# Diagonal-block sums over 64 key rows, without the zero-filled copy of the values

## What was changed

The matmul of the first block reads 64 partitions of `dec` and of `c_sb` (0-63 for tile 0, 64-127 for tile 1) in place of 128 partitions of `dec` and `c_first`. The matmul of the second block stays as it was. The tile `c_first`, its zeroing on GpSimd, its two loads per batch, and the waits on them are gone.

```diff
-        c_first = sb("c_first", [P, 2, T, C, U * W])
...
-            def load_first(b):
-                r = b.k % 2
-                if b.follows(2):
-                    sp.wait_ge(*summed[1].of(b - 2))
-                for t in range(T):
-                    rows = slice(t * Q, (t + 1) * Q)
-                    sp.dma_start(c_first[rows, r, t, :, :], context(b)[rows, t, :, :]).then_inc(first_in[r], 16)
...
-            sp.wait_ge(first_zeroed, 1)
-            load_first(ZERO)
...
-                if live(m) and live(m + 1):
-                    load_first(m + 1)
...
-                    pe.wait_ge(first_in[b.k % 2], b.count(32, 32, 2))
                 for u in range(U):
                     for c in range(C):
                         at = c % 2 * HEAD
                         heads_dec = dec[:, b.k % 2, c // 2 * U + u, at:at + HEAD]
                         cols = slice(u * W, (u + 1) * W)
-                        for rows, slot, src in ((slice(0, Q), 0, c_first[:, b.k % 2, t, c, cols]),
-                                                (slice(Q, P), 1 + t, c_sb[:, r, t, c, cols])):
-                            last = mm(work_ps[rows, u, c * W:(c + 1) * W], heads_dec[:, slot * Q:(slot + 1) * Q], src,
-                                      start=True, stop=True)
+                        for rows, slot, keys_of in ((slice(0, Q), 0, slice(t * Q, (t + 1) * Q)),
+                                                    (slice(Q, P), 1 + t, slice(0, P))):
+                            last = mm(work_ps[rows, u, c * W:(c + 1) * W], heads_dec[keys_of, slot * Q:(slot + 1) * Q],
+                                      c_sb[keys_of, r, t, c, cols], start=True, stop=True)
...
-            pl.memset(c_first[:, :, :, :, :], 0.0).then_inc(first_zeroed, 1)
-            pool.wait_ge(first_zeroed, 1)
```

More of the change, by code:

```diff
@@ L234, in build_kernel @@
         keys_in = [sem(f"keys_in{r}") for r in range(RING)]
-        first_in = [sem(f"first_in{r}") for r in range(2)]
         stored = sem("stored")
@@ L238, in build_kernel @@
         scan_consts_in, weights_in = sem("scan_consts_in"), sem("weights_in")
-        pool_set, dve_set, first_zeroed = sem("pool_set"), sem("dve_set"), sem("first_zeroed")
+        pool_set, dve_set = sem("pool_set"), sem("dve_set")
         weights_split, ffn_w_set, whole_set = sem("weights_split"), sem("ffn_w_set"), sem("whole_set")
```

## The computation

```python
x = x + mlstm(layernorm(x), ctx, ctx, ...)     # 128 batches, S=256 rows, E=512, 8 heads of 64
x = x + ffn(layernorm(x), ...)                 # 512x512, fp8 operands

# mlstm, per head:
log_D = tril(cs[:, None] - cs[None, :]) + ig   # decay of key t as query s sees it
D = exp(log_D - max(log_D, -1))
C = (q @ k.T / sqrt(64)) * D                   # zero above the diagonal
h = (C / (max(abs(C.sum(-1)), exp(-max_log_D)) + eps)) @ v     # then a norm per head
```

## Baseline

| | before |
|---|---|
| device time, median of 3 runs | 283.54 us (280.29 to 284.63) |
| profiled execution, its own time | 281.26 us |
| profiled execution, span of the slowest core | 279.5 us (cores 273.3 to 279.5) |
| TensorE matmul busy | 214.3 us, 77% |
| TensorE weight load busy | 141.7 us, 51% |
| VectorE busy | 225.4 us, 81% |
| ScalarE busy | 164.8 us, 59% |
| GpSimd busy | 181.1 us, 65% |
| DMA | 52.48 MB, 188 GB/s mean |
| chain that ended last | PE 45%, DVE 27%, issue 14%, ACT 8%, DMA 4% |

### Profiler output for the unedited kernel

The page is one execution under the profiler, slowest core; times in us unless marked ns, Lnnn a source line. Parts: engine busy times, 40 slices in busy tenths (PEclk is TensorE's granted clock), DMA queues, the critical chain, the costliest instruction groups (busy, mean ns, idle before and its releaser), DMA issues.

```text
span 279.5 us, 10159 instructions; the slowest of 8 cores (273.3 to 279.5 us)
## 1 busy us (share of the span) xinstructions
PE 214.3 (77%) x3963; PEld 141.7 (51%) x3978; DVE 225.4 (81%) x554; ACT 164.8 (59%) x394; POOL 181.1 (65%) x164
## 2 busy tenths in 40 slices
PE   0069660086598789999979899987999999987385
PEld 0055420042476566667656666755666766654131
DVE  1988613999928789999898989879898999999943
ACT  1068830244077678968887795866656647645150
POOL 8360040299094698687688769759879797779700
PEclk9999997559689999999999999999999999999959
DMA  5998894696216747988858669657466536323013
GB/s 130 296 338 212 254 329 127 168 311 192 72 46 182 206 116 225 287 232 247 261 202 257 188 206 245 202 187 196 141 193 215 175 118 198 108 94 123 2 75 150
DMA packets 19179, 52.48 MB, mean 188 GB/s; under 512 B 3832, under 2 KB 6008, under 8 KB 19128
## 3 DMA queue, kind: packets, MB, share of 16 engines
q1 hardware_dynamic: 19128, 51.79, 60.5%
HBM read 41.72 MB, written 10.06 MB: 185 GB/s over the span
## 4 chain that ended last, share of the span: by engine, by line
PE 45%; DVE 27%; issue 14%; ACT 8%; DMA 4%; POOL 1%; DVEq 1%; SPq 0%; ACTq 0%; POOLq 0%
PE work L685 10%; PE y L734 7%; PE qk L651 5%; DVE bn L1160 4%; PE turn L572 3%; ACT zq L983 2%; PE work L664 2%; PE y L732 2%; DMA x_sb<-in_x 2%; PE work L698 2%; PE y L712 2%; PE turn L585 2%; DVE dec L1194 2%; PE arg L631 2%; DVE o_sb L1295 2%
## 5 line engine op out<-in xcount | busy, mean ns | idle before, releaser
L398 POOL TENSOR_TENSOR x<-x,w_out 128x512 f32<-128x512 f32 x30 | 43.0, 1434 | 2.1
L393 POOL TENSOR_TENSOR x<-x,h_r 128x512 f32<-128x512 f32 x30 | 32.4, 1080 | 18.3 <-DVE x L1245 14.5
L685 PEld LDWEIGHTS work<-c_first,dec 128*64 128x64 f32 x512 | 32.4, 137 | 11.8 <-issue 11.7
L685 PE MATMUL work<-c_first,dec 128*64 128x65 f32 x512 | 36.5, 224 | 2.3 <-DVE carry L1201 1.4
L651 PE MATMUL qk<-qT,kT 64*64 64x128 f32 (+1 forms) x1024 | 29.4, 253 | 10.2 <-DVE dec L1194 10.2
L685 PE MATMUL work<-c_sb,dec 128*64 128x65 f32 x512 | 36.8, 224 | 0.5 <-issue 0.5
L403 POOL TENSOR_TENSOR x<-x,o_sb 128x512 f32<-128x512 f32 x29 | 36.8, 1288 | 0.0
L651 PEld LDWEIGHTS qk<-qT,kT 64*64 64x64 f32 x1024 | 25.1, 136 | 16.3 <-issue 13.3
L837 ACT ACTIVATE dec<-arg 128x384 f32<-128x384 f32 x64 | 30.5, 477 | 4.8 <-PE arg L634 4.8
L685 PEld LDWEIGHTS work<-c_sb,dec 128*64 128x64 f32 x512 | 32.4, 138 | 0.6 <-issue 0.6
L1160 DVE BATCH_NORM_STATS2 bn<-x_sb 128x6 f32<-128x512 f32 x32 | 21.4, 685 | 11.9 <-issue 10.5
(11 more groups left out here) (169 smaller groups left out, 555.4 us busy)
## 6 DMA issues: line engine op xcount, KB each, us to landing
c_sb<-in_ctx SPq DMA_DIRECT2D x16, 520.0 KB, 7.3
x_sb<-in_x SPq DMA_DIRECT2D x16, 512.0 KB, 6.8
kT<-in_keys SPq DMA_DIRECT2D x16, 512.0 KB, 7.8
o_sb<-in_x SPq DMA_DIRECT2D x16, 512.0 KB, 5.4
out<-o_sb SPq DMA_DIRECT2D x15, 512.0 KB, 3.5
c_first<-in_ctx SPq DMA_DIRECT2D x32, 130.0 KB, 5.4
arg_queries<-query_parts SPq DMA_DIRECT2D x16, 144.0 KB
query_parts<-arg_queries SPq DMA_DIRECT2D x2, 576.0 KB
```

Of the source, the lines that this page charges most:

```text
L393: eng.tensor_tensor(h, h, h_r[:, t * NH:(t + 1) * NH].unsqueeze(2).broadcast_to([P, NH, DH]), ALU.mult).then_inc(h_normed[t].sem, 1)
L398: eng.tensor_tensor(h, h, w_out[:, :], ALU.mult).then_inc(h_scaled[t].sem, 1)
L685: last = mm(work_ps[rows, u, c * W:(c + 1) * W], heads_dec[:, slot * Q:(slot + 1) * Q], src, start=True, stop=True)
```

## Forecast, written ahead of the run

TensorE was taken to set the pace: 283.5 us plus 76 us for shape changes over 32 calls, less 12 us of idle time, is about 347 us, given as 345 us, 8 times in 10 between 300 and 362 us.

## Timing with the edit

Slower: a run takes 41.3% more time than it did.

The changed kernel takes 400.12 us (median of 4 runs, 396.0 to 402.09) against 283.24 us: a ratio of 1.4131, 95% interval 1.4044 to 1.4218. It lies 38 us above the range that was given. Ratios and their intervals leave out executions in a slower state, in which the cores of one die show a lower clock, while medians count all, and the trace of the last experiment is of such an execution.

A forecast was written before the change was run, and what follows sets the result against it.

The forecast's parts named there:

- way to no loss at all: Diagonal-block matmuls: different columns stay side by side whatever their rows; about 281 us; chance of within 2% was 0.11.
- The transfers are worth nothing: Removed loads and zeroing of the copy lie beside TensorE's path, DMA share 0.58; given no time.
- Side-by-side running is lost: Diagonal-block matmuls: the two column halves no longer overlap; if only this is lost, 30 to 40 us more, about 315 us.
- The price of a call: Diagonal-block call: 16 matmuls at 0.21 us, 3.36 us in place of 0.98; 76 us more over 32 calls.
- Idle time: TensorE idles 26 us in the steady stretch; perhaps 12 us of that takes up some of the added time.

The follow-up runs named there:

- the last experiment: The changed kernel with four more dense bf16 matmuls, whose output nothing reads, in each call: 397.38 us, 1.3941 times the kernel before.

## Looking back

### Why the forecast had the side and the cause, and not the size

**The main cause** is that the change makes the row shape of neighbouring TensorE matmuls alternate, 64 by 64 and 128 by 64, in 32 calls of the diagonal sums with 16 matmuls each. With the first block's matmul put back to 128 rows, everything else as changed (the keys that it must not see are then left in), the kernel took 283.8 us against 400.1. With all the 64-row matmuls of a call ahead of the 128-row ones it took 311.0, with the shapes in twos 340.0 (one run). A call takes 2.12, 3.11 and 4.09 us with 1, 8 and 15 changes inside it, 0.14 us for each. The forecast's way to no loss at all, that the 0.15 us it had read between two other shapes was only a wait on a semaphore, falls with this: inside a call no matmul waits for anything, and 0.15 us stands at every change. The Trainium skill, "TensorEngine Tiling (Array Packing)", Key Properties, says that a change of tiling mode drains TensorE; these runs agree, with 0.14 us each.

**The transfers are worth nothing: right.** The forecast gave no time to the copy that is no longer loaded (HBM reads fell from 41.72 to 37.46 MB on the profiled core). The kernel without the copy but with one shape took 1.0064 times the time of before (1.0023 to 1.0104).

**Side-by-side running is lost: right, and a part only.** The kernel before with its two halves in groups, all of one shape, took 300.8 us (one run); a call went from 1.08 to 1.81 us, 23 us for the 32 calls.

**The price of a call: the step that failed first.** A matmul on f32 shows as two records. The forecast took 0.15 us for the change and 0.06 us for the second record of the same matmul, 0.21 us a matmul, 2.4 us more a call and 76 us in all. The 0.15 us was right, though it had been read from another change of rows. The 0.06 us was read where no change had gone before. Behind a change the second record starts 0.11 us after the first, and only the third and fourth of one shape follow at 0.06 us. A matmul takes 0.26 us, a call 3.0 us more, 96 us in all. This is 20 us of the 53 us between the 347 us of the sum and the measured 400.

**The clock: a term that was left out.** The granted clock in the stretch from the first call to the last was 1.00 before, and the sum had no term for it. It fell to 0.89. The windows of the changed kernel show TensorE recorded without a gap at either level:

```profile
252.00:255.00 3.00, 3.00 (x27) 2.16 (x26) 2.92 (x6) 1.12 (x2) 1.04 (x1) 1.00 0.00 0
256.00:260.00 4.00, 4.00 (x50) 3.06 (x50) 2.57 (x11) 1.75 (x3) 1.43 (x2) 0.50 0.39 119
```

Busy for 3.00 of 3.00 us at full clock, 2.4 GHz, through the first part of a call of alternating shapes (from 252.3 us), and busy for 4.00 of 4.00 us at half, 1.2 GHz, through its end and the work behind it. Of the 115 us by which the stretch grew, 24 us are neither longer calls nor idle time taken up. A call takes 4.09 us at full clock and 6.50 us at half. With four dense matmuls put into each call, 17 us of added work, the clock went back to 0.96 and the kernel took 397.4 us, no more than without them. So the clock costs some 17 to 24 us. That the sparser work in the calls lowers it is supported by this run and by the 0.99 of the kernel with the shapes in twos, but not shown. The Trainium skill, "TensorE: Matmul & The Clock Gate", Part 1, has a gate with these two levels, set by how busy TensorE has been; the levels agree with the windows, and here the engine's busy share gave no sign of the fall.

**Idle time: over-counted.** The forecast let 12 us of the added time vanish in TensorE's gaps, out of 26 us in a stretch of 210 us that reached beyond the calls. Between the first call and the last it idled 13.05 us before and 7.57 us after; 5.5 us were taken up.

The three together, 20 us for the second records, 24 for the clock and 6.5 for the idle time, are 51 of the 53 us.

### What to carry to other kernels

Zero rows cost TensorE nothing here: the 128-row and the 64-row matmul have the same 0.06 us from record to record. Saving rows pays only if neighbours in the program keep one tile shape; count the changes of shape and price each at what the trace shows for one, with the slower record behind it. When a change leaves TensorE more time between records, as here, give the clock a term of its own, and read it in the slices of the granted clock, not in the busy share.

### What the runs showed of the hardware that was not expected

- Behind a change of tile shape the next record of the same half of the columns starts after 0.11 us, the ones after it after 0.06 us; in all a change costs 0.14 us, the same from 1 to 8 changes inside a call as from 8 to 15.
- Matmuls in the two halves of the columns run side by side when their shape is one and they alternate in the program: a call of 32 records takes 1.08 us alternating and 1.81 us one half after the other.
- The granted clock fell to half while TensorE was recorded as busy throughout, and four added matmuls a call brought it back from 0.89 to 0.96 without making the kernel slower. A call took 4.09 us at full clock and 6.50 us at half.
